# The binary experts of a four-layer fusion kernel as one written-out block, with the sums of signs in two column halves

**Profiler page.** How to read it: one execution, slowest core, us unless ns; L and a number is a source line. 1 busy time by engine, 2 the same in 40 slices (tenths; PEclk the granted TensorE clock), 3 DMA queues, 4 the chain that set the end, 5 groups by cost and what they waited for, 6 DMA issues and landing times. The chain is left out here.

```text
span 1325.6 us, 29788 instructions
## 1 busy us (share of the span) xinstructions
PE 1103.2 (83%) x11757; PEld 609.2 (46%) x11757; DVE 950.4 (72%) x2128; ACT 487.4 (37%) x943; POOL 244.7 (18%) x309
## 2 busy tenths in 40 slices
PE   4987389999999999999966899997695799678960
PEld 2321245556555555555555433333343544378750
DVE  0776468888889899898634555556346899589977
ACT  2210245355534343343414544443311244523225
POOL 0000720000010100010013000000000177777600
PEclk9999679999999999999976699998897687899995
DMA  6001310000000000000010253430102101111101
GB/s 222 16 10 52 79 61 2 3 1 3 2 3 10 12 2 3 2 2 3 9 56 13 53 115 79 84 65 19 39 17 64 12 9 10 10 9 10 9 2 33
DMA packets 54996, 40.02 MB, mean 30 GB/s; under 512 B 27459, under 2 KB 51523, under 8 KB 53844
## 3 DMA queue, kind: packets, MB, share of 16 engines
q1 hardware_dynamic: 49748, 36.57, 11.1%
q0 software_dynamic: 5120, 1.65, 1.7%
HBM read 14.67 MB, written 4.94 MB: 15 GB/s over the span
## 5 line engine op out<-in xcount | busy, mean ns | idle before, releaser
L1118 DVE CUSTOM_DVE_ANT_0 ps<-ps,arena 128x512 f32<-128x512 f32 (+3 forms) x384 | 209.0, 594 | 65.2 <-PE ps L896 64.1
L1064 ACT ACTIVATE arena<-ps 128x512 f32<-128x512 f32 (+1 forms) x320 | 160.0, 552 | 211.8 <-PE ps L921 211.7
L910 PE MATMUL ps<-arena 32*128 32x256 f32 (+3 forms) x1856 | 214.4, 351 | 2.9 <-ACT arena L1064 2.3
L896 PE MATMUL ps<-arena 32*128 32x512 f32 (+3 forms) x768 | 169.3, 540 | 9.7 <-DVE arena L1118 9.0
L910 PEld LDWEIGHTS ps<-arena 32*128 32x128 f32 (+1 forms) x1856 | 138.9, 184 | 73.0 <-issue 49.8
L1883 POOL DMA_INDIRECT arena<-node_table,arena x160 | 151.9, 950 | 56.0 <-issue 48.4
L1471 DVE TENSOR_SCALAR arena<-ps 128x704 bf16<-128x704 f32 x96 | 85.6, 891 | 78.0 <-PE ps L1414 78.0
L835 POOL TENSOR_SCALAR_AFFINE_SELECT arena<-arena 128x512 f32<-128x512 f32 (+1 forms) x72 | 41.5, 597 | 462.0 <-ACT arena L1064 415.4
L943 PE MATMUL ps<-arena 128*32 128x256 f32 (+3 forms) x1856 | 110.3, 322 | 0.9 <-POOL arena L835 0.3
L1451 ACT ACTIVATE arena<-ps 128x704 bf16<-128x704 f32 x96 | 72.3, 757 | 97.0 <-PE ps L1414 97.0
L947 PE MATMUL ps<-arena 128*32 128x256 f32 (+3 forms) x1856 | 106.5, 312 | 0.4 <-issue 0.4
(11 more groups left out here) (301 smaller groups left out, 1769.9 us busy)
## 6 DMA issues: line engine op xcount, KB each, us to landing
arena<-arena SPq DMA_DIRECT2D x144, 88.0 KB, 2.2
arena<-in_L_tok_d_gamma_batched SPq DMA_DIRECT2D x4, 1024.0 KB, 9.8
arena<-node_table,arena POOLq DMA_INDIRECT x160, 2.4
arena<-xT SPq DMA_DIRECT2D x8, 264.0 KB, 4.1
xT<-in_L_ffn_edge_index SPq DMA_DIRECT2D x2, 1024.0 KB, 7.8
dT<-arena SPq DMA_DIRECT2D x12, 88.0 KB, 2.1
out_h<-h SPq DMA_DIRECT2D x3, 352.0 KB, 3.0
arena<-in_x SPq DMA_DIRECT2D x4, 256.0 KB, 8.6
```

The costliest lines, as they stand in the source:

```text
L896: last = pe.matmul(to[:, hd % 2, at:at + wd], qu[r, P * j:P * j + P], ku[r, lo:lo + wd], start=(at == 0), stop=True, skip_group_check=True)
L910: pe.matmul(to[0:r, hd % 2, at:at + wd], ku[d, P * j:P * j + r], qu[d, lo:lo + wd], start=(at == 0), stop=False, skip_group_check=True)
L1064: last = act.activation(to[:, x, 0:at + wd], src[:, x, 0:at + wd], ACT.Exp, scale=unit)
L1118: last = dve.tensor_tensor_reduce(tile, tile, distance[:, first:first + wd], 1.0, most if lo > 0 else -3e38, ALU.add, ALU.max, most)
```

**Starting point.**

- time, median of three runs: 1336.1 us
- the profiled execution's own time, and its span: 1327.35 us, 1325.6 us
- TensorE busy, whole span: 1103.2 us (83%)
- VectorE, ScalarE busy, whole span: 950.4 us (72%), 487.4 us (37%)
- first block: first gate matmul to last copy into `aT`: 711.67 to 747.53 us
- second block: first mix to the end of the last eviction: 758.30 to 919.03 us
- sign on VectorE (L1471), mean; x96: 891 ns
- sign on ScalarE (L1451), mean; x96: 757 ns
- granted TensorE clock, 720 to 770 us and 770 to 920 us: 0.67 and 1.00 of full
- busy TensorE, 800 to 840 us (of 40 us): 39.15 us
- busy VectorE and ScalarE, 800 to 840 us: 22.90 and 18.03 us

**Task.**

```python
# h: 4224 tokens x 64; E = 8 experts; weight: 8 x 64 x 64
def _L0_ffn_ref(x, weight, proj_w, proj_b, scale):
    gate = bin_gate(sigmoid(einsum('hbi,ei->hbe', x, proj_w) + proj_b))  # 1.0 where > 0.5
    w  = einsum('hbe,heio->hbio', gate, weight)    # a 64 x 64 matrix of its own for each token
    xb = sign(x)
    wb = sign(w)
    y  = einsum('hbi,hbio->hbo', xb, wb)           # sums of 64 signs
    return y * scale

h = h + _L0_ffn_ref(_layernorm(h), weight, proj_w, proj_b, scale)
```

**Change tried.**

`binary_experts` becomes one block. The gates are computed for 11 tiles at a time, in three PSUM banks; eight product buffers (two before) separate VectorE from TensorE. Stacks hold two chunks each, in two buffers, and SyncE loads them as soon as the tiles they need are in `aT`. The 34 warming matmuls and the barrier are gone. All 192 steps are written out. TensorE issues `mix(n)`, `mix(n + 1)`, `add(n - 2)`, `add(n - 1)`. The two matmuls of `add` write to partitions 0 to 63 and 64 to 127 of a bank; after 16 steps ScalarE copies the bank to `total`, a further matmul (`join`) adds its halves, and VectorE scales the outcome into `dT`.

```diff
-def stay_warm(pe, m, bank, n): ...
-    an = [ar.take(P, IN * E, BF16) for _ in range(2)]
+    an = [ar.take(P, IN * E, BF16) for _ in range(NAN)]          # NAN = 8
-    stack = [ar.take(96, NG * CH, BF16)... for _ in range(3)]
+    stack = [ar.take(96, NG * 2 * CH, BF16)... for _ in range(2)]
+    total = [ar.take(P, CH, BF16) for _ in range(2)]
...
         def _(sp):
+            def load(double, lo, hi):
+                first = 2 * CH * double
+                sp.wait_ge(kept, (first + hi + P - 1) // P)
+                if double >= 2:
+                    sp.wait_ge(mixed, 2 * PR * (double - 1))
+                for s in range(3):
+                    for r in range(4):
+                        sp.dma_start(stack[double % 2]...[32 * s:32 * s + 32, :, r, lo:hi],
+                                     aT[32 * r:32 * r + 32, :, first + lo:first + hi]).then_inc(...)
+            load(0, 0, CH)
+            load(0, CH, 2 * CH)
+            for double in range(1, NCK // 2):
+                load(double, 0, 2 * CH)
...
         def _(pe):
+            def mix(n):
+                ck, g = n // PR, n % PR
+                if n == 0:
+                    pe.wait_ge(kept, NT)
+                    pe.wait_ge(w_placed, 192)
+                if g == 0:
+                    wait_stacked(pe, ck)
+                if n >= 3:
+                    wait_signed(pe, n - 3)
+                at = CH * (ck % 2)
+                for f in range(2):
+                    last = pe.matmul(ps[:, 2 * (n % 3) + f, 0:CH], wl[:, P * (2 * g + f):P * (2 * g + f) + P],
+                                     stack[ck // 2 % 2][:, g, at:at + CH], start=True, stop=True)
+                last.then_inc(mixed, 1)
+            def add(n):
+                ck, g = n // PR, n % PR
+                if g == 0 and ck >= 2:
+                    pe.wait_ge(sum_kept, ck - 1)
+                wait_signed(pe, n)
-                settle(pe)
                 for f in range(2):
-                    last = pe.matmul(ps[0:D, sum_bank[q], 0:CH], pair_sum_big if on_dve[n] else pair_sum, sgn[m_ % NS][:, f, :],
-                                     start=(n == 0 and f == 0), stop=(n == PR - 1 and f == 1))
+                    last = pe.matmul(ps[D * f:D * f + D, 6 + ck % 2, 0:CH], pair_sum_big if n % 2 else pair_sum, sgn[n % NS][:, f, :],
+                                     start=(g == 0), stop=(g == PR - 1))
                 last.then_inc(summed, 1)
+            def join(ck):
+                pe.wait_ge(collected, ck + 1)
+                pe.matmul(ps[0:D, 6 + ck % 2, 0:CH], pair_sum, total[ck % 2], start=True, stop=True).then_inc(whole, 1)
+            project(0)
+            project(1)
+            for t in range(4):
+                turn(t)
+            project(2)
+            for t in range(4, NT):
+                turn(t)
-            stay_warm(pe, m, 0, 34)
-            with pe.Fori(0, NCK // Q) as k:
-                mix(k, 0)
-                mix(k, 1)
-                for m_ in range(Q * PR):
-                    if m_ + 2 < Q * PR:
-                        mix(k, m_ + 2)
-                    add(k, m_)
+            for n in range(0, STEPS + 2, 2):
+                if n < STEPS:
+                    mix(n)
+                    mix(n + 1)
+                if n >= 2:
+                    add(n - 2)
+                    add(n - 1)
+                if n % PR == 6 and n > PR:
+                    join(n // PR - 1)
+            join(NCK - 1)
```

More of the change, by code:

```diff
@@ L458, in _ @@
                 finish(pair, 1)
[L461 to L465, removed]
 def norm(m, r, loads, clear=None):
@@ L1256, in binary_experts @@
     NQ, NG = IN * E // P, IN // 4
-    NP = NG * 2
+    NAN, NS, THIRD = 8, 4, NT // 3
+    NCK, PR = N // CH, NG
+    STEPS = NCK * PR
     aT = ar.take(P, NQ * N, BF16).rearrange("p (q t) -> p q t", q=NQ)
-    an = [ar.take(P, IN * E, BF16) for _ in range(2)]
+    an = [ar.take(P, IN * E, BF16) for _ in range(NAN)]
     sg = ar.take(P, NT * D, BF16)
     gate = ar.take(P, NT * E, BF16)
-    stack = [ar.take(96, NG * CH, BF16).rearrange("p (g t) -> p g t", g=NG) for _ in range(3)]
+    stack = [ar.take(96, NG * 2 * CH, BF16).rearrange("p (g t) -> p g t", g=NG) for _ in range(2)]
     wf = ar.take(96, NG * OUT)
@@ L1265, in binary_experts @@
     wl = ar.take(96, NG * 2 * P, BF16)
-    NS = 4
     sgn = [ar.take(P, 2 * CH, BF16).rearrange("p (n t) -> p n t", n=2) for _ in range(NS)]
+    total = [ar.take(P, CH, BF16) for _ in range(2)]
     pair_sum, pair_sum_big = ar.take(P, D, BF16), ar.take(P, D, BF16)
@@ L1271, in binary_experts @@
     sc = ar.take(D, 1)
-    loaded, w_in, wstep, w_placed, zeroed = sem("c_loaded"), sem("c_w_in"), sem("c_wstep"), sem("c_w_placed"), sem("c_zeroed")
+    loaded, w_in, wstep, w_placed = sem("c_loaded"), sem("c_w_in"), sem("c_wstep"), sem("c_w_placed")
     logits, gates, signs, made, turned, kept = (sem("c_" + s) for s in ("logits", "gates", "signs", "made", "turned", "kept"))
+    stacked, first_stacked, mixed = [sem(f"c_stacked_{i}") for i in range(2)], sem("c_first_stacked"), sem("c_mixed")
+    sign_act, sign_dve, summed, collected, whole, sum_kept = (
+        sem("c_" + s) for s in ("sign_act", "sign_dve", "summed", "collected", "whole", "sum_kept"))
     sg3 = sg.rearrange("p (k d) -> p k d", d=D)
@@ L1276, in binary_experts @@
     wl4 = wl.rearrange("p (g f i o) -> p g f i o", g=NG, f=2, i=2)
+    LOGITS_AT = (6, 7, 5)
     def loads(sp):
@@ L1292, in binary_experts, with wait_stacked, wait_signed @@
     norm(m, 1, loads, ones_row)
+    def wait_stacked(eng, ck):
+        if ck == 0:
+            eng.wait_ge(first_stacked, 192)
+        else:
+            eng.wait_ge(stacked[ck // 2 % 2], 192 * (ck // 4 + 1))
+    def wait_signed(eng, n):
+        eng.wait_ge(sign_dve if n % 2 else sign_act, n // 2 + 1)
     with nc.Block() as block:
@@ L1295, in _ @@
         def _(sp):
-            sp.wait_ge(wstep, 5)
-            sp.wait_ge(zeroed, 1)
+            sp.wait_ge(wstep, 6)
             for s in range(3):
@@ L1302, in _ @@
                                  wsplit[s][at:at + E].rearrange("p (g o) -> p g o", g=NG)).then_inc(w_placed, 16)
-            sp.wait_ge(w_placed, 192)
+            def load(double, lo, hi):
[5 more added lines that the diff above has]
+                    for r in range(4):
+                        sp.dma_start(stack[double % 2].rearrange("p (q r) t -> p q r t", r=4)[32 * s:32 * s + 32, :, r, lo:hi],
+                                     aT[32 * r:32 * r + 32, :, first + lo:first + hi]).then_inc(first_stacked if hi == CH else stacked[double % 2], 16)
+            load(0, 0, CH)
+            load(0, CH, 2 * CH)
+            for double in range(1, NCK // 2):
+                load(double, 0, 2 * CH)
         @block.gpsimd
         def _(pool):
-            pool.memset(wl, 0.0).then_inc(zeroed, 1)
+            pool.memset(wl, 0.0).then_inc(wstep, 1)
             hi, mid, lo = wsplit
@@ L1310, in _ @@
             pool.tensor_copy(hi, wf).then_inc(wstep, 1)
-            pool.wait_ge(wstep, 1)
+            pool.wait_ge(wstep, 2)
             pool.tensor_tensor(wf, wf, hi, ALU.subtract).then_inc(wstep, 1)
-            pool.wait_ge(wstep, 2)
+            pool.wait_ge(wstep, 3)
             pool.tensor_copy(mid, wf).then_inc(wstep, 1)
-            pool.wait_ge(wstep, 3)
+            pool.wait_ge(wstep, 4)
             pool.tensor_tensor(wf, wf, mid, ALU.subtract).then_inc(wstep, 1)
-            pool.wait_ge(wstep, 4)
+            pool.wait_ge(wstep, 5)
             pool.tensor_copy(lo, wf).then_inc(wstep, 1)
@@ L1321, in _, with project, turn @@
         def _(pe):
[L1322 to L1327, removed]
+            def project(g):
+                for i in range(THIRD):
+                    t = THIRD * g + i
+                    last = pe.matmul(ps[:, LOGITS_AT[g], E * i:E * i + E], xT[:, P * t:P * t + P], pw, start=True, stop=True)
+                last.then_inc(logits, 1)
+            def turn(t):
                 pe.wait_ge(made, t + 1)
@@ L1330, in _ @@
                     pe.wait_ge(kept, t - 2)
-                pb = ps[:, b, :].bitcast(BF16)
+                pb = ps[:, 1 + t % 3, :].bitcast(BF16)
                 for q in range(NQ):
-                    last = pe.transpose(pb[:, P * q:P * q + P], an[t % 2][:, P * q:P * q + P], identb[:])
+                    last = pe.transpose(pb[:, P * q:P * q + P], an[t % NAN][:, P * q:P * q + P], identb[:])
                 last.then_inc(turned, 1)
+            def mix(n):
[12 more added lines that the diff above has]
+                last.then_inc(mixed, 1)
@@ new lines, in add @@
+            def add(n):
[3 more added lines that the diff above has]
+                wait_signed(pe, n)
+                for f in range(2):
+                    last = pe.matmul(ps[D * f:D * f + D, 6 + ck % 2, 0:CH], pair_sum_big if n % 2 else pair_sum, sgn[n % NS][:, f, :],
+                                     start=(g == 0), stop=(g == PR - 1))
+                last.then_inc(summed, 1)
```

(61 more changed lines are left out.)

**After the run.** New time over old: 0.9579, so faster.

Ten executions each: 1282.63 us median (1267.98 to 1302.77) against 1335.64 us (1330.58 to 1342.61). The ratio is 0.9579, with a 95% interval from 0.9544 to 0.9615; that is 56 us of 1335.64 us, with an interval from 51 to 61 us.

What follows compares the result with a forecast made beforehand. TensorE was taken to set the pace of the steps. Steps 42 us, plus front 13, less 4 of costs, made 51 us less: 1284 us, between 1266 and 1306.

Steps and rivals of the forecast that it cites:

- TensorE's issue sets their pace: Steps: TensorE sets the pace, one step every 0.82 us; VectorE and ScalarE wait for it in between.
- adds on two column halves stream side by side: Steps, add: its two matmuls write different column halves and run side by side; two steps stream 0.88 us.
- each turn between mix and add loses 0.11 us: Steps: 0.11 us lost at each turn; two steps lose two to four turns, 1.10 to 1.32 us instead of 1.64.
- matmuls of retention at 0.17 us each: Retention: column-half matmuls cost 0.17 us each, against 0.45 us for a full one; ground for expecting halves side by side.
- The term that was mis-sized: Steps: with 1.2 us, 96 double steps take 115 us instead of 157, 42 us less.
- The front: Ahead of the first mix: stacks loaded during the turning, mixing starts at about 745 us instead of 758.3, 13 us less.
- The forecast's 10.9 us: Front: time between the start of the warming matmuls and the first mix, which waits for the first stack.
- What stands against it: Block: costs set against the gains, 4 us in the sum.
- slow first steps: Start of the steps: some 2 us of steps at the lower clock before TensorE speeds up.
- the last collect and join: End of the steps: 1.3 us against the gain.
- a wait for the second stack: Steps: waits for the second stack, perhaps 1 us against the gain.
- The way to a slower kernel: Steps without warming matmuls: clock stays at half, two steps 1.98 us, about 1354 us; slower given 0.04.

**Why the prediction was right, and which term it mis-sized.**

1284 us was forecast and 1282.63 measured. **The main cause is the steps:** two of them took 1.64 us and take 1.12, and 96 x 0.52 is 49.9 us. About 28 us of that come from the two matmuls of an add running side by side, about 21 us from half as many turns, that is, changes between mix and add. The shorter front, the part ahead of the first mix, gives 15.0 us more.

**Why the steps are shorter.** The forecast said that TensorE's issue sets their pace, that adds on two column halves stream side by side, and that each turn between mix and add loses 0.11 us. These hold. With both matmuls of an add put back on one half, two steps took 1.41 us, 0.29 more, which is two streams of 0.149 us, the distance of two starts in the trace. On two halves the two matmuls of an add start 3 ns apart. The forecast had taken this from matmuls of retention at 0.17 us each; that mean runs over nine shapes, and those of 352 columns took 16.3/80 = 0.20 us, still less than half of the 0.45 us of a full one. With the order of one mix and one add put back, and the warming matmuls so that the clock was full, they took 1.35 us, 0.23 more, which is two turns. With both undone they took 1.64 us, the pace before. The stretches agree: from the first mix to retention it is 112.5 us in the changed kernel with the warming matmuls put back, 28.7 us more with one half (141.2), 21.4 us more with the old order and warming (133.9), 50.1 us more with both undone (162.6), all at the full clock. The two parts add up, and the written-out code gives the steps nothing beyond them.

The loss at a turn isn't the waits: the changed kernel and the one with the old order have the same number of them in the code, TensorE stands still in them for 1.6 us in all in the first and 1.3 us in the second, and only the count of turns differs. The Trainium skill, "TensorEngine Tiling (Array Packing)", section "Tiling Modes", says that changing the tiling mode drains TensorE; mix works on 128 columns and add on 64. The trace agrees with a loss at each change of shape, 0.10 to 0.12 us: four mixes take 0.70 us where 0.60 streams, four adds 0.42 where 0.30 streams. That a drain is the reason, and not something else that comes with the change, no run here shows.

**The term that was mis-sized.** The forecast left open whether a double step loses two turns or four, and reckoned with 1.2 us, 42 us in all. It loses two: 1.12 us, 49.9 us. Four matmuls of one shape stand together, and the wait between `mix(n)` and `mix(n + 1)` opens no gap: the four mixes start 0.149 us apart.

**The front.** Forecast 13 us, from loading the stacks while tiles are turned; measured 15.0, from the block's start to the first mix (46.7 us before, 31.7 after). The reason was right for most of it: with the stacks loaded only after the last tile, the first mix came 9.4 us later in the trace and the median rose to 1294.02 us. The other 5.6 us weren't tried apart; 4.3 us of them is that the turning ends 31.6 us after the block's start instead of 35.9. The forecast's 10.9 us from the start of the warming matmuls to the first mix are 10.3 in the trace (747.98 to 758.30); no sum used them.

**What stands against it.** Forecast 4 us for slow first steps, the last collect and join, and a wait for the second stack; measured 4.2. The steps at the half clock cost 2.8 us where 2 were forecast (115.3 us from the first mix to retention, 112.5 with the warming), but not in the way forecast: the clock wasn't at half when the steps began. It was at 1.00 of full from 736.0 to 745.5 us, at the end of the turning, at 0.50 from 746.5 to 752.0 us, during the first steps, and then at 1.00 again. With one half, and with both undone, it was 1.00 from 737 to 760 us, with no warming either. Filling, draining and the joins cost 1.4 more than before: 161.0 us less 96 x 1.64 leaves 3.6, 112.5 less 96 x 1.12 leaves 5.0. The wait for a second stack, put at 1 us, didn't come, so the sum came out by misses that cancel.

In sum 49.9 + 15.0 - 4.2 = 60.7 us; the block starts 1.9 us later in the profiled execution (713.48 instead of 711.63), and retention 58.9 us earlier. The executions put the gain at 51 to 61 us. The forecast of 51 us lies at the low end, by the step's size. That the time came out within 1.4 us is luck in part: the terms in the traces sum to 10 us more than forecast, while the two medians differ by 53.0 us, and the unchanged graph layer behind this block took 269.9 us in the profile before and 284.9 after, at granted clocks of 0.85 and 0.81. Taken off the 1336.1 us known then, 51 us would have given 1285, not 1284.

**The way to a slower kernel** was a clock that stays at half without the warming matmuls, then about 1354 us. It is a real danger and not the usual case. In the changed kernel's profile the clock rose after some 7 us of steps, and of its ten executions none came near 1354 us; the longest, 1302.77 us, had a mean granted clock of 0.866 where the others had 0.884 to 0.898. With the stacks loaded late, one execution of five had the clock at 0.50 from 760 to 920 us, 2.0 us for two steps, and took 1356.3 us, while the median was 1294.02. TensorE had idled 10.2 us before its first mix; that this was the reason isn't shown, since with the old order the clock also went to 0.50 as the steps began, and stayed there, after a wait of only 0.8 us. With the old order three executions of four took 1387 to 1395 us, with both undone four of ten took 1354 to 1355 us where the other six took 1317 to 1334, with one half none of four was slow, and with the warming none of eight. Removing the warming is worth 3.6 us in the two traces, which the measured times (0.9608 and 0.9579 of before, with intervals that overlap) don't resolve, and it is paid for with that danger.

**What to carry to other kernels.**

Where TensorE is bound and its matmuls use 64 columns, put independent sums on the two column halves and add the halves once at the end: here 28 us for 384 matmuls, against one small matmul and a copy per 16 steps. Let matmuls of one shape stand together, as far as the buffers allow, for each change of shape cost about 0.11 us here. And find what the first instruction of a stage waits for: here a load, which cost 9.4 us when it began only after the last tile.

**What the runs showed of the hardware.**

**A turn costs nearly the same at both clocks.** With the old order at the half clock a step took 1.13 us, of which three streams of 0.293 us (the distance of two starts) are 0.88: 0.25 us for two turns. At the full clock it took 0.675 us, of which three streams of 0.149 are 0.45: 0.23 us.

**The half clock can last.** With the old order and no warming, TensorE counted as busy for all of 760 to 960 us, at a granted clock of 0.50; in three executions out of four the time was near 1390 us, in the fourth 1300.41. In the profile the clock had been 1.00 from 734.0 to 743.5 us, while tiles were turned, and was 0.50 from 744 us on; the first mix started at 743.11 us. With 7.5 us of warming matmuls ahead of the first mix it was 1.00 from 740 us to the end of the steps, and all four executions took 1295 to 1305 us. What decides it in a single execution remains open.

**VectorE and GpSimd hold each other up.** In the changed kernel VectorE reaches its work while GpSimd still clears and splits the weights. A scaling of 128 x 64 elements that took 0.17 us before took 3.50 us, from 713.53 to 717.03 us, just as long as GpSimd's memset (713.48 to 716.99). Products of 0.69 us took up to 2.6 us each, eleven of them 12.82 us where the next eleven took 6.71, and GpSimd's subtractions 2.44 us instead of 2.12:

```profile
713.48 3.51 POOL L1328 MEMSET arena<- 96x4096 bf16 x1 [18.76 <-POOLq L482]
...
717.26 12.82 DVE L1450 TENSOR_TENSOR arena<-arena 128x512 bf16<-128x512 bf16 x11
718.07 2.44 POOL L1333 TENSOR_TENSOR arena<-arena 96x1024 f32<-96x1024 f32 x1
...
730.27 6.71 DVE L1450 TENSOR_TENSOR arena<-arena 128x512 bf16<-128x512 bf16 x11
```

The Trainium skill, "SBUF — State Buffer", section "Who interferes with whom", says that the two share a pair of ports, and that when VectorE works in a mode that uses both of its pairs, whichever of the two starts first holds the shared pair for its whole instruction. The scaling, started 0.05 us after the memset and ended 0.04 us after it, agrees; in which mode it ran isn't shown. What it cost the block wasn't tried, but it lay on the path: VectorE worked with hardly a pause from 713.53 us to the end of its last product at 743.89 us, and the last tile was turned right after.
